# Silu on ScalarE in place of tanh and a VectorE product, with a new order of steps on all queues

**Trace summary.** The page is one execution under the profiler, slowest core; times in us unless marked ns, Lnnn a source line. Parts: engine busy times, 40 slices in busy tenths (PEclk is TensorE's granted clock), DMA queues, the critical chain, the costliest instruction groups (busy, mean ns, idle before and its releaser), DMA issues.

```text
span 192.8 us, 3057 instructions; the slowest of 8 cores (190.5 to 192.8 us)
## 1 busy us (share of the span) xinstructions
PE 177.8 (92%) x1172; PEld 150.0 (78%) x1172; DVE 131.3 (68%) x224; ACT 110.8 (57%) x194; POOL 54.5 (28%) x65
## 2 busy tenths in 40 slices
PE   7499999999999999999999999999999987887780
PEld 7378788898889878999999999999999763444330
DVE  0369567767784684764656545549999478999864
ACT  4265471575358419615366556466598869777530
POOL 2000160114007813000015000114060236978490
PEclk9969999999999999999999999999999999999998
DMA  6898999761630069256698697999000000020025
GB/s 91 210 316 280 279 277 312 289 247 14 262 111 0 3 123 202 92 121 208 236 141 222 98 204 161 250 249 309 9 2 2 3 0 0 2 109 3 0 112 214
DMA packets 12590, 27.76 MB, mean 144 GB/s; under 512 B 1696, under 2 KB 4768, under 8 KB 12576
## 3 DMA queue, kind: packets, MB, share of 16 engines
q1 hardware_dynamic: 9968, 24.43, 41.6%
q0 software_dynamic: 2608, 3.15, 11.0%
HBM read 28.62 MB, written 2.10 MB: 159 GB/s over the span
## 4 chain that ended last, share of the span: by engine, by line
PE 79%; DVE 11%; DMA 4%; ACT 3%; issue 1%; POOL 1%; SPq 0%; DVEq 0%
PE kg L652 15%; PE kg L658 15%; PE kg L655 15%; PE single L717 4%; PE single L684 4%; PE double L800 4%; DMA w_raw<-in_w_chunks_dram 4%; PE double L664 3%; PE double L758 3%; DVE sm L992 3%; DVE kT_room L1000 2%; PE double L696 2%; PE single L664 2%; PE double L698 2%; PE double L697 2%; PE double L826 2%
## 5 line engine op out<-in xcount | busy, mean ns | idle before, releaser
L652 PE MATMUL kg<-kT_parts,w_parts 128*128 128x256 f32 x128 | 37.2, 291 | 0.0
L658 PE MATMUL kg<-kT_parts,w_parts 128*128 128x256 f32 x128 | 36.2, 283 | 0.0
L655 PE MATMUL kg<-kT_parts,w_parts 128*128 128x256 f32 x128 | 36.2, 283 | 0.0
L854 DVE TENSOR_TENSOR w_parts<-w_raw,w_parts 128x1024 fp32r<-128x1024 f32 x22 | 28.2, 1281 | 11.4 <-ACT w_parts L490 11.3
L652 PE MATMUL kg<-ctxT_parts,w_parts 128*128 128x512 f32 x64 | 27.0, 423 | 2.8 <-ACT w_parts L468 2.8
L658 PE MATMUL kg<-ctxT_parts,w_parts 128*128 128x512 f32 x64 | 25.7, 401 | 0.0
L655 PE MATMUL kg<-ctxT_parts,w_parts 128*128 128x512 f32 x64 | 25.6, 400 | 0.0
L490 ACT ACTIVATE w_parts<-w_raw 128x1024 fp32r<-128x1024 f32 x22 | 23.2, 1053 | 4.1 <-PE kg L658 3.9
L401 POOL TENSOR_SCALAR var_eps<-sq_sum 128x1 f32<-128x1 f32 x12 | 2.8, 237 | 79.2 <-ACT deviations L552 79.1
L655 PEld LDWEIGHTS kg<-kT_parts,w_parts 128*128 128x128 f32 x128 | 24.5, 191 | 0.2
L652 PEld LDWEIGHTS kg<-kT_parts,w_parts 128*128 128x128 f32 x128 | 24.5, 191 | 0.2
(11 more groups left out here) (195 smaller groups left out, 373.4 us busy)
## 6 DMA issues: line engine op xcount, KB each, us to landing
w_raw<-in_w_chunks_dram SPq DMA_DIRECT2D x22, 512.0 KB, 6.8
ctxT_raw<-in_ctx_T_dram SPq DMA_DIRECT2D x8, 256.0 KB, 8.3
xs<-in_x_dram SPq DMA_DIRECT2D x4, 512.0 KB, 14.0
ctx_raw<-in_ctx_dram SPq DMA_DIRECT2D x4, 512.0 KB, 8.1
out_dram<-xs SPq DMA_DIRECT2D x8, 256.0 KB, 2.1
w_raw<-in_w_chunks_dram SPq DMA_DIRECT2D x4, 256.0 KB, 8.0
ctx_raw<-in_w_gate_T_dram POOLq DMA_DIRECT2D x1, 1024.0 KB, 11.6
wuT<-in_w_up_T_dram POOLq DMA_DIRECT2D x1, 1024.0 KB, 21.1
```

Of the source, the lines that this page charges most:

```text
L652: nc.tensor.matmul(bank, w_hi[:, i % 2, k, :], of_hi, start=(k == 0), stop=False)
L655: nc.tensor.matmul(bank, w_hi[:, i % 2, k, :], of_lo, start=False, stop=False)
L658: ins = nc.tensor.matmul(bank, w_lo[:, i % 2, k, :], of_hi, start=False, stop=(k == KD - 1))
L854: nc.vector.tensor_tensor(w_lo[:, i % 2, :, :].rearrange("p k m -> p (k m)"), w_raw[:, i % RAW, :], w_hi[:, i % 2, :, :].rearrange("p k m ...
```

**Old kernel.**

- time, three runs: median 194.43 us (194.07 to 218.16)
- the profiled execution: 194.77 us, span 192.8 us on the slowest core (190.5 to 192.8 over the eight)
- TensorE busy: 177.8 us, 92%
- VectorE busy: 131.3 us, 68%
- ScalarE busy: 110.8 us, 57%
- GpSimd busy: 54.5 us, 28%
- chain that ended last: TensorE 79%, VectorE 11%, DMA 4%, ScalarE 3%

**Reference program.**

```python
# x: (32, 128, 1024); every step is residual
x = x + tanh(g_xattn[0]) * softmax(layernorm(x) @ ctx^T) @ ctx
x = x + tanh(g_ffn[0]) * lora_moe(layernorm(x))          # router softmax over 8 heads of rank 16
x = x + tanh(g_xattn[1]) * cross_attention(layernorm(x), ctx, Wq, bq, Wk, bk)
x = x + tanh(g_ffn[1]) * quantized_ffn(layernorm(x))

# quantized_ffn, H = 1024, I = 512
qg, sg = dynamic_quant(x, inv_gate)          # round(x * inv / scale), scale = max|x * inv| / 127 per token
qu, su = dynamic_quant(x, inv_up)
gate = (qg @ w_gate.T) * sg * s_wgate
up   = (qu @ w_up.T)   * su * s_wup
inter = clip(silu(gate) * up, -10, 10).astype(bfloat16)
qi, si = dynamic_quant(inter, inv_inter)
out = (qi @ w_down.T) * si * s_wdown
```

**Change tried.** ScalarE computes Silu of the gate itself. VectorE's product with (tanh + 1) and its halving of the row of scales go; GpSimd now multiplies Silu's output, so it waits for ScalarE, where before it ran beside it. On ScalarE the first gate step now stands behind the last exponential (scores1.3). The lists of steps of all five queues are in a new order: at the start, around the batches' steps between the projections, and in the FFN (gate ahead of up in most places). The whole diff:

```diff
@@ -24,52 +24,52 @@
 
 SCHEDULE = {
     "tensor": """
-project.0-1 project.8-9 warm.0 project.2 project.10 project.3 warm.1 project.11 project.4-7 project.12-15 turn1.0
-scores0.0 project.16-17 turn_probs0.0 project.18-22 pv0.0 turn1.1 project.23 scores0.1 project.24-27 turn2.0
-project.28 low.0 project.29-30 turn_probs0.1 project.31-38 turn_low.0 project.39-42 lora.0 pv0.1 project.43-46 turn1.2
-project.47 scores0.2 turn2.1 project.48 low.1 project.49-53 turn_probs0.2 turn_low.1 project.54-55 lora.1 pv0.2
-project.56 turn1.3 project.57-62 turn2.2 project.63 low.2 project.64-68 scores0.3 project.69-74 turn_low.2
-project.75-87 lora.2 project.88-94 turn_probs0.3 project.95-98 pv0.3 project.99-117 turn2.3 project.118-119 low.3
-project.120-126 turn_low.3 project.127-128 turn3.0 project.129-133 scores1.0 project.134-136 turn_probs1.0 turn3.1
-lora.3 project.137-139 pv1.0 project.140-151 scores1.1 project.152-158 turn_probs1.1 project.159-166 pv1.1
-project.167-175 turn3.2 project.176-191 turn_u.0 turn_g.0 scores1.2 gate.0 turn_probs1.2 turn3.3 pv1.2 scores1.3 up.0
-turn_u.1 turn_probs1.3 turn_g.1 pv1.3 gate.1 turn_inter.0 down.0 up.1 turn_g.2 turn_u.2 gate.2 up.2 turn_g.3 turn_u.3
-gate.3 up.3 turn_inter.1 down.1 turn_inter.2 down.2 turn_inter.3 down.3
+warm.0 project.0-1 project.8 warm.1 project.9 project.2 project.10 project.3 project.11 turn1.0 project.4-5 scores0.0
+project.6-7 turn1.1 project.12-15 scores0.1 project.16 turn_probs0.0 project.17-20 turn_probs0.1 project.21-22 pv0.0
+project.23-29 turn2.0 project.30-31 low.0 project.32-36 turn_low.0 project.37-39 lora.0 pv0.1 project.40-41 turn1.2
+project.42-43 scores0.2 project.44-45 turn2.1 turn_probs0.2 project.46-47 low.1 project.48-51 turn_low.1 project.52-55
+lora.1 project.56-60 pv0.2 turn1.3 project.61-71 scores0.3 project.72-73 turn2.2 project.74-79 low.2 project.80-82
+turn_probs0.3 project.83-86 turn_low.2 project.87-102 lora.2 project.103 pv0.3 project.104-118 turn2.3 project.119-125
+low.3 project.126-138 turn_low.3 project.139-141 turn3.0 project.142 lora.3 project.143-147 scores1.0 project.148-150
+turn_probs1.0 project.151 turn3.1 project.152 pv1.0 project.153-156 turn3.2 project.157-159 scores1.1 project.160-164
+turn_probs1.1 project.165-167 pv1.1 project.168-178 turn3.3 project.179-191 turn_g.0 turn_u.0 scores1.2-3
+turn_probs1.2 gate.0 turn_probs1.3 pv1.2 turn_u.1 turn_g.1 up.0 pv1.3 gate.1 turn_inter.0 up.1 down.0 turn_g.2
+turn_u.2 gate.2 turn_g.3 up.2 turn_u.3 gate.3 turn_inter.1 up.3 down.1 turn_inter.2 down.2 turn_inter.3 down.3
 """,
     "vector": """
-ctxT.0 first.0 ctxT.1 first.2 first.1 ctxT.2-3 first.3 ctxT.4-7 stats1.0 norm1.0 weights.2 bias.0 project.7 scores0.0
-stats1.1 norm1.1 small.0 turn_probs0.0 weights.3 pv0.0 project.15 norm2.0 weights.4 scores0.1 stats1.2 project.23
-low.0 route.0 project.31 weights.5 split_up.0 turn_probs0.1 norm1.2 turn_low.0 weights.6 lora.0 pv0.1 stats1.3 norm2.1
-project.39 low.1 weights.7 scores0.2 route.1 project.47 turn_low.1 turn_probs0.2 norm1.3 lora.1 pv0.2 norm2.2
-project.55 weights.8 norm3.0 low.2 weights.9 route.2 project.63 scores0.3 weights.10 turn_low.2 weights.11 lora.2
-weights.12 turn_probs0.3 weights.13 pv0.3 weights.14 norm2.3 weights.15 norm3.1 low.3 weights.16 route.3 turn_low.3
-weights.17 scores1.0 norm3.2 weights.18 turn_probs1.0 lora.3 pv1.0 weights.19 scores1.1 weights.20 norm3.3 codes.0
-turn_probs1.1 weights.21 pv1.1 weights.22 scales.0 weights.23 halve.0 codes.1 scales.1 scores1.2 turn_probs1.2 gate.0
-pv1.2 scores1.3 halve.1 silu.0 turn_probs1.3 scale_i.0 pv1.3 codes.2 gate.1 scales.2 down.0 codes.3 scales.3 gate.2
-silu.1-2 scale_i.1 gate.3 scale_i.2 silu.3 down.1 scale_i.3 down.2-3
+first.0 ctxT.0-1 first.2 ctxT.2 stats1.0 ctxT.3 norm1.0 first.1 ctxT.4-5 stats1.1 ctxT.6-7 scores0.0 norm1.1 bias.0
+first.3 project.7 weights.2 scores0.1 project.15 small.0 turn_probs0.0 weights.3 pv0.0 norm2.0 split_up.0
+turn_probs0.1 project.23 weights.4 low.0 stats1.2 route.0 turn_low.0 norm1.2 weights.5 project.31 lora.0 pv0.1
+project.39 stats1.3 scores0.2 norm2.1 weights.6 turn_probs0.2 low.1 route.1 project.47 weights.7 turn_low.1 norm1.3
+lora.1 weights.8 project.55 pv0.2 project.63 weights.9 norm2.2 scores0.3 weights.10-11 low.2 route.2 turn_probs0.3
+turn_low.2 weights.12-13 lora.2 norm3.0 pv0.3 weights.14 norm2.3 weights.15-16 low.3 weights.17 route.3 weights.18
+turn_low.3 weights.19 scores1.0 norm3.1-2 turn_probs1.0 lora.3 weights.20 pv1.0 scores1.1 weights.21 turn_probs1.1
+norm3.3 codes.0 pv1.1 weights.22 scales.0 weights.23 codes.1 scales.1 scores1.2 gate_down.0 scores1.3 turn_probs1.2
+gate.0 pv1.2 turn_probs1.3 silu.0 pv1.3 codes.2 scale_i.0 gate.1 scales.2 codes.3 down.0 scales.3 silu.1 gate.2
+scale_i.1 silu.2 gate.3 scale_i.2 silu.3 down.1 scale_i.3 down.2-3
 """,
     "scalar": """
-ctxT.0 first.0 ctxT.1 first.2 first.1 ctxT.2-3 first.3 ctxT.4-7 project.7 weights.2 turn1.0 ctx.0 project.15 scores0.0
-small.0 turn_probs0.0 weights.3 turn1.1 mean2.0 weights.4 turn2.0 scores0.1 project.23 split_up.0 low.0 ctx.1
-project.31 turn_probs0.1 weights.5 project.39 turn_low.0 weights.6 mean3.0 mean2.1 turn1.2 project.47 ctx.2 turn2.1
-ctx.3 weights.7 low.1 scores0.2 turn_probs0.2 turn_low.1 mean3.1 mean2.2 weights.8 project.55 turn1.3 turn2.2
-project.63 weights.9 low.2 project.71 weights.10 project.79 weights.11 turn_low.2 scores0.3 project.87 weights.12
-turn_probs0.3 project.95 weights.13 mean3.2 project.103 weights.14 mean2.3 weights.15 project.111 turn2.3 project.119
-weights.16 low.3 turn_low.3 weights.17 turn3.0 project.127 scores1.0 weights.18 turn_probs1.0 turn3.1 project.135
-mean3.3 mean4.0 project.143 weights.19-20 scores1.1 norm4.0 project.151 turn_probs1.1 project.159 weights.21-22
-mean4.1 project.167 project.175 weights.23 norm4.1 turn3.2 project.183 scale_g.0 scale_u.0 project.191 turn_u.0
-turn_g.0 scale_g.1 scores1.2 turn_probs1.2 turn3.3 gate.0 scale_u.1 mean4.2 scores1.3 turn_probs1.3 norm4.2 turn_u.1
-turn_g.1 scale_i.0 mean4.3 turn_inter.0 norm4.3 scale_g.2 scale_u.2 turn_g.2 turn_u.2 gate.1 scale_g.3 gate.2
-scale_u.3 turn_g.3 turn_u.3 scale_i.1 gate.3 turn_inter.1 scale_i.2 turn_inter.2 scale_i.3 turn_inter.3
+ctxT.0-1 first.0 first.2 ctxT.2-4 first.1 ctxT.5 turn1.0 ctxT.6-7 scores0.0 first.3 turn1.1 project.7 weights.2 ctx.0
+project.15 weights.3 turn_probs0.0 scores0.1 small.0 ctx.1 project.23 mean2.0 split_up.0 weights.4 turn_probs0.1
+turn2.0 low.0 project.31 weights.5 turn_low.0 weights.6 project.39 mean3.0 turn1.2 mean2.1 ctx.2 scores0.2 turn2.1
+weights.7 turn_probs0.2 project.47 low.1 turn_low.1 project.55 weights.8 mean3.1 ctx.3 mean2.2 project.63 weights.9
+turn1.3 scores0.3 turn2.2 project.71 weights.10-11 low.2 turn_probs0.3 project.79 turn_low.2 weights.12 project.87
+weights.13 project.95 weights.14 project.103 mean3.2 mean2.3 project.111 weights.15 turn2.3 weights.16 project.119
+weights.17 project.127 low.3 weights.18 turn_low.3 project.135 turn3.0 weights.19 project.143 scores1.0 turn_probs1.0
+weights.20 turn3.1 mean3.3 mean4.0 weights.21 project.151 norm4.0 scores1.1 project.159 turn_probs1.1 project.167
+weights.22 mean4.1 turn3.2 weights.23 project.175 norm4.1 scale_g.0 project.183 scale_u.0 project.191 turn3.3 turn_g.0
+scores1.2 scale_g.1 turn_u.0 scores1.3 turn_probs1.2 scale_u.1 turn_probs1.3 gate.0 mean4.2 turn_g.1 norm4.2 mean4.3
+turn_u.1 scale_i.0 turn_inter.0 norm4.3 gate.1 scale_u.2 scale_g.2 turn_g.2 turn_u.2 scale_g.3 scale_u.3 gate.2
+turn_g.3 scale_i.1 turn_u.3 turn_inter.1 gate.3 scale_i.2 turn_inter.2 scale_i.3 turn_inter.3
 """,
     "gpsimd": """
-var1.0 ctx.0 var1.1 var2.0 var1.2 ctx.1 var2.1 var1.3 ctx.2-3 load_ffn.1 var3.0-1 var2.2 var3.2 var2.3 load_ffn.0
-load_ffn.2 var3.3 var4.0 codes.0 var4.1 codes.1 gate.0 var4.2 silu.0 codes.2 var4.3 gate.1 codes.3 down.0 gate.2
-silu.1-2 gate.3 silu.3 down.1-2
+var1.0-1 ctx.0-1 var2.0 var1.2 var2.1 var3.0 ctx.2 var1.3 var2.2 ctx.3 var3.1 var2.3 var3.2 load_ffn.1 var4.0
+load_ffn.0 var3.3 codes.0 var4.1 load_ffn.2 codes.1 gate.0 var4.2 silu.0 codes.2 var4.3 codes.3 gate.1 down.0 silu.1
+gate.2 silu.2 gate.3 silu.3 down.1-2
 """,
     "sync": """
-ctxT.0 first.0 ctxT.1 first.2 first.1 ctxT.2-3 first.3 ctxT.4-7 x.0 bias.0 w.2 ctx.0 x.1 small.0 w.3 x.2 ctx.1 w.4
-up.0 down.0 x.3 w.5-7 ctx.2-3 w.8 ii.0 w.9-12 row.0 w.13 row.1 w.14-15 row.2 w.16-18 row.3 w.19-20 row.4 w.21-23
+first.0 ctxT.0-1 first.2 ctxT.2 x.0 ctxT.3-4 first.1 ctxT.5 x.1 ctxT.6-7 first.3 bias.0 w.2-3 ctx.0-1 small.0 up.0
+w.4-5 down.0 ii.0 x.2 w.6-7 x.3 w.8 ctx.2-3 w.9-11 row.0 w.12 row.1 w.13-14 row.2 w.15-16 row.3 w.17-20 row.4 w.21-23
 store.0-7
 """,
 }
@@ -217,7 +217,7 @@
 
         ffn = [kT_room[:, 0, :], ctx_room[:, :], kT_room[:, 1, :], w_room[:, 0:4 * D]]
         codes_g, codes_u = ([t[:, n * D:(n + 1) * D] for t in ffn] for n in range(2))
-        gate, half_tanh, xs_i = ([t[:, n * HALF:(n + 1) * HALF] for t in ffn] for n in range(3))
```

(36 more changed lines are left out.)

**Outcome.** Change in run time: +2.3%.

The kernel with the change takes 199.04 us (median of 6 runs, 197.48 to 199.63) against 194.31 us before (median of 6 runs, 193.83 to 218.52): a ratio of 1.023, 95% interval 1.020 to 1.026. Two of the six runs before, at 218 us, fell in a slower state that this chip shows in some executions whatever the kernel, and ratios are taken without such runs. The kernel with the change is slower, and outside the predicted range.

A forecast was written before the change was run, and what follows sets the result against it. TensorE was taken to bound the kernel until about 150 us, VectorE from 160 to 170 us. Savings of 0.6 + 0.5 + 0.9 + 0.1, some 2.1 us, off 194.4 gave 192.3 us, between 189.6 and 194.6.

The forecast's parts named there:

- the one on TensorE between the projections: Until about 150 us TensorE has no idle time to speak of; its matmuls only change order, which can win only at the start.
- the sum of savings behind them: Behind 150 us: savings of 0.6, 0.5, 0.9 and 0.1 us shorten the chain by some 2.1 us in all.
- the new start: At the first projection: weights load ahead of the context, but more loads must land before its second step; nothing, plus or minus 1 us.
- batch 3's probabilities: Ahead of 160 us: if they come earlier, TensorE's idle 0.6 us goes.
- the tanh that leaves the chain: Between batch 3's two roundings: tanh's 0.52 us moves behind both, counted as 0.5 us saved.
- a copy that runs beside the last up product: At the last up product: copying batch 1's turned codes beside it saves an estimated 0.6 to 0.9 us, counted as 0.9.
- 0.1 for the gate: In the chain at the end: one gate takes 1.90 us against 1.96 before, counted as 0.1 us saved.
- the latency of one gate: At each gate: hardly changes, as Silu's 0.63 us ahead of GpSimd's 1.27 makes 1.90 us against 1.96 before.
- the table load: On ScalarE behind the last exponential: costs 1.28 us, once, where ScalarE has 2.4 us free in 10.
- The rival: Whole kernel: start 1 us later, some 3 us dense-stretch waits, batch 3 delayed; about 199 us; over 2% slower given 0.05.

**Why the prediction was wrong.**

The prediction was 192.3 us, and 199.04 us was measured, against 194.31 us before. The main cause of the loss is the new order of steps, not Silu: by the medians of the cores the last projection ends 2.2 us later (147.5 against 145.3 us), and the stretch from there to the end takes 46.0 us in place of 43.95. With the old tanh arithmetic under the new orders the kernel took 1.016 times the time of before (1.007 to 1.025), with the same wait of 3.5 us on TensorE and a stretch of 46.1 us behind the projections. The loss has two halves that were measured alone: the new orders only up to the last projections gave 1.015 (1.008 to 1.021), the new orders only behind them, with Silu, 1.015 (1.008 to 1.022), and both together 1.023. Two steps of the prediction failed, the one on TensorE between the projections and the sum of savings behind them; a third term, TensorE's clock, was not in it.

**The stretch of the projections.** The prediction held that up to 150 us TensorE stays as busy as it was and only does its matmuls in another order, and it counted the new start as nothing, plus or minus 1 us. This step failed. Of the 2.2 us by which the projections end later, 0.9 us is the turn of batch 3's third norm, which moved from behind the projections to between them, 0.9 us is one new wait, and the remaining 0.4 us, taken by difference, is the start, within the 1 us allowed. (The first projection itself starts 1.2 us later, 8.8 against 7.6 us by the medians; the warm-up matmuls now stand ahead of it.) The wait, in the timeline after:

```profile
135.06 2.15 POOL L435 TENSOR_TENSOR kT_room<-kT_room,ctxT_raw 128x1024 f32<-128x1024 bf16 x1
...
136.09 1.68 DVE L910 TENSOR_SCALAR xn<-xs,neg_mean,rstd 128x1024 f32<-128x1024 f32 x1
...
137.69 1.21 DVE L997 TENSOR_TENSOR kT_room<-kT_room,ctxT_raw 128x1024 f32<-128x1024 bf16 x1
...
138.82 1.27 DVE L981 SCALAR_TENSOR_TENSOR xs<-double,sm,xs 128x1024 f32<-128x1024 f32 x1
...
140.02 1.21 DVE L855 TENSOR_TENSOR w_parts<-w_raw,w_parts 128x1024 fp32r<-128x1024 f32 x1
...
141.29 0.38 PE L653 MATMUL kg<-kT_parts,w_parts 128*128 128x256 f32 x1 [0.87 <-DVE w_parts L855]
```

The new list of VectorE puts a norm, a code product and a residual addition between two splits of weights. The norm moreover runs into GpSimd's product, which started before it: it takes 1.68 us here, and 0.81 us where GpSimd is idle. The last split comes 0.87 us late for TensorE. All eight cores have this wait, 0.87 to 0.89 us; with the new orders only up to the last projections all eight have it too, and with the new orders only behind the projections none has more than 0.2 us of it.

**The sum of savings behind the projections.** The prediction took 2.1 us off the chain at the end: 0.6 for batch 3's probabilities, 0.5 for the tanh that leaves the chain, 0.9 for a copy that runs beside the last up product, 0.1 for the gate. The parts came in kind, and the sum did not. Batch 3's addition to the residual starts 12.4 us behind the end of the projections in place of 14.6 us. The gate step left the chain between batch 3's two roundings (ScalarE's scaling of its codes). The copy of batch 1's codes runs beside the up product, so that the down product follows at once:

```profile
182.53 1.89 PE L801 MATMUL double<-wuT,w_room 128*128 128x512 bf16 x8
184.25 1.89 PE L827 MATMUL single<-wdT,ctx_room 128*128 128x512 bf16 x8
```

Before, 0.9 us lay between the two (the up product ended at 179.66, the down product started at 180.57):

```profile
177.77 1.89 PE L800 MATMUL double<-wuT,w_room 128*128 128x512 bf16 x8
...
180.57 1.90 PE L826 MATMUL single<-wdT,ctx_room 128*128 128x512 bf16 x8 [0.69 <-ACT ctx_room L594]
```

But these terms were taken off a chain that was assumed to stay, and the order had made another the last. Batch 2's addition starts 8.3 us behind the end of the projections and not 7.2 us, because TensorE now does batch 3's scores (about 2 us) ahead of it; from there the norm, GpSimd's product, batch 3's norm and product, and VectorE's scaling of batch 0 follow one another. Batch 2's first turn starts 24.3 us behind the end of the projections, against 21.7 us before. Batch 3's lead of 2.2 us was worth nothing, since it queued behind batch 2 on ScalarE and GpSimd.

**The products that form the codes.** The prediction had no term for them, so their times stood as before: 2.15 us on GpSimd for batch 2, 1.72 us on VectorE for batch 3. Under the new order the two engines reach the same batch's products together, and the later one stands still: GpSimd's product of batch 2 took 3.18 us on every core, VectorE's of batch 3 took 3.03 to 3.04 us:

```profile
162.14 1.22 DVE L997 TENSOR_TENSOR kT_room<-kT_room,ctxT_raw 128x1024 f32<-128x1024 bf16 x1 [0.30 <-ACT kT_room L568]
162.18 3.18 POOL L435 TENSOR_TENSOR kT_room<-kT_room,ctxT_raw 128x1024 f32<-128x1024 bf16 x1 [0.29 <-ACT kT_room L568]
...
167.88 2.15 POOL L435 TENSOR_TENSOR w_room<-w_room,ctxT_raw 128x1024 f32<-128x1024 bf16 x1 [1.35 <-ACT w_room L568]
...
168.07 3.04 DVE L997 TENSOR_TENSOR w_room<-w_room,ctxT_raw 128x1024 f32<-128x1024 bf16 x1
```

The same two products before:

```profile
159.78 2.15 POOL L435 TENSOR_TENSOR kT_room<-kT_room,ctxT_raw 128x1024 f32<-128x1024 bf16 x1
...
167.88 1.72 DVE L1000 TENSOR_TENSOR w_room<-w_room,ctxT_raw 128x1024 f32<-128x1024 bf16 x1
```

The one that starts first keeps its own time (1.22, 2.15), and the other takes longer by nearly what is left of the first when it starts. The Trainium skill, "SBUF — State Buffer", section "SBUF: two separate sides", calls the port pair of these two engines an exclusive lock that the first to start holds for its whole instruction, for a VectorE operation with two SBUF inputs against a GpSimd operation that reads SBUF. The trace agrees: by that rule the long spans are 1.18 us of standing and 2.00 of work on GpSimd, and 1.96 and 1.08 us on VectorE. That this is the cause of the loss is not shown, though: with both products of batches 2 and 3 on VectorE, one after the other, the kernel took 199.06 us against 199.52 us for the change on the same chip. No run here takes the collision away without giving VectorE more work.

**The clock was left out.** In the kernel before no core's TensorE has a granted clock below 1.00 between 150 and 180 us, and with the old end under the new orders ahead of it none has between 160 and 180 us. With the change all eight fall between 160 and 180 us, from 2.4 to 1.2 GHz. On three cores it falls 17 to 18 us behind the projections, just after TensorE has stood for 2.9 us, and on five 23 to 26 us behind them, within or after its next wait of 3.5 us. Where it falls decides the price. On the three early cores the slower matmuls run into the wait ahead of batch 2's turn, which shrinks from 3.5 to 1.8 us; that turn starts 24.3 us behind the projections on early and late cores alike, and the stretch is 44.9 us. On the five late cores the fall meets batch 2's turn and products, and the stretch is 45.9 to 46.5 us. On the slowest core, where the fall lasts longest, the eight matmuls of batch 2's gate took this long, against 1.90 us for the same eight before:

```profile
174.64 3.48 PE L801 MATMUL double<-ctx_raw,kT_room 128*128 128x512 bf16 x8 [0.26 <-ACT kT_room L581]
```

So of the 2.6 us that the stretch grew on the slowest core (43.9 to 46.5 us), some 1.6 us is the clock and, by difference, 1.0 us is the chain, which is also what the early cores show (44.9 against 43.95 us); that the chain should have lost 0.9 us with the moved turn makes its own loss about 1.9 us. With the 1.8 us by which this core's projections end later (146.4 to 148.2 us) that gives the 4.4 us between the two spans, 192.8 and 197.2 us.

**The gate and the table load.** The prediction held that the latency of one gate hardly changes and that the table load fits into ScalarE's free time. As an account of one gate this held: Silu 0.63 and GpSimd's product 1.28 us. With Tanh called in Silu's place, so that no second load is needed, the chain did not move: batch 2's norm started 12.7 us behind the projections in both. The time was 1.012 of before (1.009 to 1.014) on a chip where the change itself was not measured, so that in time up to 2 us of the load's cost stay open. The Trainium skill, "ScalarE: Activation LUTs", section "What ACT_TABLE_LOAD costs", states about 1283 ns for the load and a further 1380 ns for a drain. The trace has the load at 1.28 us and no room for such a drain: the operation ahead of the load ends at 155.64 us, the load starts at 155.66 us, and Silu starts at 156.95 us, so that the switch cost 1.3 us of ScalarE here. What the step priced at nothing is GpSimd's new wait for ScalarE. With Silu and the old orders the kernel took 207.17 us in its fastest run against 197.60 us: GpSimd stood 8.4 us in front of batch 1's gate and could not get to batch 3's product. The new orders answer that edge; they give back about half of the 9.6 us (the two were measured on different chips) and still lose 4.7 us against tanh with its own lists.

**The rival** named in the prediction, 199 us by a later start, 3 us of waits in the dense stretch and a late batch 3, hit the time, but not by its own parts, so that is in good part luck. Measured were 0.4 us of start, 0.9 us of wait and 0.9 us of a moved turn ahead of the end of the projections, and 2.1 us behind it, through batch 2 and the clock; batch 3 came early, and the table load did not hold up the chain.

What stays open, besides the load: which step of the new end is to blame by itself. Moving the scaling of batch 0 ahead of batch 3's codes turned a 3.5 us wait into 0.8 us there and 2.4 us at the next turn, at the same total. That TensorE's list (batch 3's scores ahead of batch 2's attention product) starts the delay is read from the trace and was not tried alone.

**What to carry to other kernels.**

When a change reorders the lists of several engines, do not subtract savings from the old chain: follow each batch through the new lists to the buffer or bank that the next one needs, and look for the chain that becomes the last. Moving an elementwise step to another engine can add an edge between two engines that had none there, and that edge can cost more than the operation (here some 9.6 us with the old lists, the clock's share included, for an operation of 0.63 us). When one fix only moves a wait to the next consumer at the same total, the wait's place was not its cause. When two kernels differ by 1 us, look first at where the clock fell on each core: here that alone made 1.0 to 1.6 us.

**What the runs showed of the hardware.**

VectorE and GpSimd, in products of two SBUF tensors each, ran one after the other whenever they met in the kernel after, to within 0.2 us, on all eight cores (3.18 us for a product that takes 2.15 us alone, 3.04 for one that takes 1.22). VectorE's norm, which has one large input, also took longer when it started behind such a GpSimd product, 1.68 us against 0.81. Between 160 and 180 us TensorE's granted clock fell on every core of every kernel that had the new end, except one core of the kernel with batch 0's scaling moved, and on no core of the two kernels with the old end and tanh. In one execution the last stretch took a core 44.9 or about 46 us, depending on whether the clock fell ahead of the products that the end waits for or upon them.
